# Unused TensorE products in two waits of a fused perceiver layer

**Profile.** How to read it: one execution, slowest core, us unless ns; L and a number is a source line. 1 busy time by engine, 2 the same in 40 slices (tenths; PEclk the granted TensorE clock), 3 DMA queues, 4 the chain that set the end, 5 groups by cost and what they waited for, 6 DMA issues and landing times. The chain is left out here.

```text
span 342.8 us, 8453 instructions
## 1 busy us (share of the span) xinstructions
PE 237.6 (69%) x3499; PEld 138.4 (40%) x3499; DVE 247.8 (72%) x681; ACT 101.1 (29%) x205; POOL 81.7 (24%) x69
## 2 busy tenths in 40 slices
PE   0300288836768887885987887999986895299771
PEld 0300134523364543462544564656554531065440
DVE  5988899495956788848698659798898862547143
ACT  1000056243424544426444227244433100000100
POOL 9700292053112441016320016140110000100000
PEclk9999998869969999598999899999999555559987
DMA  6600000046002832004340029460430064000000
GB/s 199 264 1 0 0 1 2 2 48 69 8 5 30 84 39 21 2 2 44 42 46 0 3 77 361 52 62 2 153 149 2 3 179 120 0 0 2 0 2 15
DMA packets 74786, 17.92 MB, mean 52 GB/s; under 512 B 72774, under 2 KB 73094, under 8 KB 73980
## 3 DMA queue, kind: packets, MB, share of 16 engines
q1 hardware_dynamic: 74076, 13.77, 21.5%
q10 hardware_dynamic: 672, 3.60, 2.8%
HBM read 12.69 MB, written 0.13 MB: 37 GB/s over the span
## 5 line engine op out<-in xcount | busy, mean ns | idle before, releaser
L1463 PE MATMUL v_ps<-qc,wv 128*128 128x512 f16 (+2 forms) x216 | 54.1, 380 | 5.9 <-DVE vt L977 4.7
L977 DVE STREAM_TRANSPOSE vt<-v_ps 128x512 f32<-128x512 f32 (+2 forms) x72 | 43.9, 641 | 7.0 <-PE v_ps L1463 6.4
L1489 PEld LDWEIGHTS z_ps<-px,vt 128*32 128x32 f32 (+1 forms) x1376 | 33.0, 133 | 25.7 <-issue 24.4
L1489 PE MATMUL z_ps<-px,vt 128*32 128x30 f32 (+1 forms) x1376 | 38.2, 217 | 4.4 <-ACT gc L597 2.0
L500 POOL TENSOR_TENSOR md<-mx,cst 128x440 f32<-128x440 f32 (+1 forms) x16 | 19.2, 1197 | 89.5 <-DVE mx L990 89.5
L397 POOL TENSOR_TENSOR qc<-fs,f 128x1320 f16<-128x1320 f32 (+1 forms) x12 | 30.0, 2503 | 35.1 <-DVE qc L1006 35.1
L641 ACT ACTIVATE px<-pn,cst 128x440 f32<-128x440 f32 (+1 forms) x48 | 27.9, 648 | 22.0 <-DVE pn L1030 22.0
L1463 PEld LDWEIGHTS v_ps<-qc,wv 128*128 128x128 bf16 x216 | 18.2, 102 | 24.6 <-DVE vt L977 7.5
L1427 PE MATMUL s_ps<-qc,qbd 128*128 128x30 f16 x688 | 19.8, 176 | 8.2 <-DVE qbd L1020 5.5
L1427 PEld LDWEIGHTS s_ps<-qc,qbd 128*128 128x128 f16 x688 | 18.9, 96 | 13.7 <-issue 12.8
L988 DVE SCALAR_TENSOR_TENSOR sc<-s_ps,cst,sc 128x440 f32<-128x440 f32 (+1 forms) x32 | 21.1, 659 | 3.9 <-ACT sc L615 3.0
(11 more groups left out here) (278 smaller groups left out, 406.3 us busy)
## 6 DMA issues: line engine op xcount, KB each, us to landing
qbd<-qc SPq DMA_DIRECT2D x36, 88.0 KB, 3.8
gate_sb<-in_gate SPq DMA_DIRECT2D x1, 2496.0 KB, 8.8
qbd<-in_up SPq DMA_DIRECT2D x1, 2496.0 KB, 10.7
oh<-in_fuse ACTq DMA_DIRECT2D x1, 1792.0 KB, 7.0
qbd<-qc SPq DMA_DIRECT2D x16, 80.0 KB, 3.3
oh<-in_moe ACTq DMA_DIRECT2D x1, 1024.0 KB, 9.4
vt<-in_ffn2a SPq DMA_DIRECT2D x1, 1024.0 KB, 5.4
vt<-in_ffn2a SPq DMA_DIRECT2D x1, 896.0 KB, 9.5
```

The costliest lines, as they stand in the source:

```text
L977: v.transpose(view(vt, 0, P, at, [[oc, n], [1, SLOT]]), v_ps[:, (c % 2) * 512:(c % 2) * 512 + n * SLOT]).then_inc(vt_ready, 1)
L1463: last = mm(v_ps[:, (c % 2) * 512:(c % 2) * 512 + n * SLOT], wv[:, w:w + P], qc[:, o:o + n * SLOT], start=part == 0, stop=part == 2)
L1489: last = mm(z_ps[p0:p0 + oc, o:o + PB * K], w, px[:, a:a + PB * K], start=True, stop=True)
```

**Timings so far.**

- median of 3: 342.26 us
- lowest, highest: 341.12, 345.19 us
- the profiled execution: 344.6 us, its span 342.8 us
- TensorE busy: 237.6 us (69%), 3499 matmuls
- VectorE busy: 247.8 us (72%)
- mean granted TensorE clock: 0.873

**Computes.**

```python
x = x + xattn(ctx_4096, layernorm(x), ...)      # W_lin1/2, W_conv1/2/3
x = x + attn(layernorm(x), ...)                 # up, gate, fuse, then the feed-forward:
#   ffn_out = silu(h @ ffn_gate_w.T) * (h @ ffn_up_w.T) @ ffn_down_w.T
x = x + ffn(layernorm(x), ...)                  # the MoE:
#   h = relu(layernorm(xf @ gw1.T + gb1) * ln_gamma + ln_beta); gates = h @ gw2.T + gb2
#   top-2 of 8 experts; out = xf @ weight.T + lora(xf)
```

**Modification.** Ahead of the wait for `xn_ready` TensorE multiplies `rhs2` 18 times by 128 of its own columns, into `banks[6]`; ahead of the wait for `xn2_ready` it does so 9 times. Each product has 128 rows, 128 weight columns and 512 moving columns. Nothing reads the results. The first 18 wait for all logarithms (`log_ready`), which read `banks[6]`.

```diff
--- before.py
+++ after.py
@@ -1602,6 +1602,13 @@
                     conv3(0, [0, 1, 2])
                     conv3(1, [0, 1])
             conv3(1, [2]).then_inc(h3_ready, 1)
+            def idle_products(n):
+
+                for i in range(n):
+                    mm(banks[6], rhs2[:, 0:P], rhs2[:, :], start=True, stop=True)
+
+            pe.wait_ge(log_ready, STEPS)
+            idle_products(18)
             pe.wait_ge(xn_ready, 1)
             for k in range(NK):
                 last = pe.transpose(banks[2][:, k * T:(k + 1) * T], h3[:, k * P:(k + 1) * P], id_sb[0:T, 0:T])
@@ -1669,6 +1676,7 @@
             pe.wait_ge(ld_down, 80)
             down(0)
             down(1).then_inc(y_ready, 1)
+            idle_products(9)
             pe.wait_ge(xn2_ready, 1)
             for k in range(NK):
                 last = pe.transpose(v_ps[:, k * T:(k + 1) * T], xn2[:, k * P:(k + 1) * P], id_sb[0:T, 0:T])
```

**After the run.** New time over old: 0.9894, so faster.

| | before | after |
|---|---|---|
| median | 342.28 us | 338.79 us |
| lowest, highest | 340.73, 346.08 us | 336.25, 342.33 us |
| the profiled execution, its span | 344.6, 342.8 us | 339.63, 337.8 us |
| mean granted clock | 0.873 | 0.888 |

The ratio is 0.9894, with a 95% interval of 0.9858 to 0.9931: faster by 1.06%, or 2.4 to 4.9 us of 342.28.

A forecast was written before the change was run, and what follows sets the result against it. One chain of dependent work sets the end, running through TensorE at half clock behind its wait. Gains of 2.1 + 1.6 + 0.8 less 0.3 make 4.2 us (1.2%): 338.2 us, 8 in 10 between 336.3 and 341.4.

The forecast's parts named there:

- the waits were free: TensorE's waits of 6.6 us before the feed-forward stage and 2.9 us before the MoE take in the unused products.
- What the full clock gives back: Feed-forward stage at full instead of half clock: about 2.1 us from projections and transposes, about 1.6 us from first 16 gate products.
- The charge for running over the wait: Ahead of the feed-forward stage, the 18 products end between 1 us early and 0.7 us late; 0.3 us charged.
- The MoE: Ahead of the MoE, nine products cost nothing; without the clock's fall the first MoE product, 2.05 us, saves about 0.8 us.
- The sum: Whole kernel: 2.1 + 1.6 + 0.8 - 0.3 = 4.2 us gained, 1.2%.
- the first and third term: About 2.1 us gained in projections and transposes ahead of the feed-forward, and about 0.8 us in the first MoE product.
- The other side: Unused products don't raise the clock before the projections, or it falls again in them; transposes start 1.1 us late: 343.3 us.
- The second half of that rival: The clock falls again in the projections' narrow matmuls, 64 columns each, so little comes back: 343.3 us.

**Why the prediction was right.**

**The main cause.** The kernel was faster by 1.06% (338.79 against 342.28 us) because TensorE's granted clock rose from half to full speed inside unused products, before the feed-forward stage, and no longer 8 us into it. With the 18 products ahead of that stage alone the kernel took 339.07 us against 341.58 us of before on that chip (ratio 0.9897, 0.9822 to 0.9971), and in the traces the stage took 20.75 us against 24.25 us. With the same number of products on a 32 x 32 corner of the array the engine was as busy, the clock stayed at 0.50 through them and the projections, and nothing was gained: 343.32 us (1.0025, 0.9978 to 1.0072).

**That the waits were free.** The prediction took the wait of 6.6 us ahead of the feed-forward stage and the one of 2.9 us ahead of the MoE as room for unused work. After the change 0.4 and 0.9 us of them were left, and the time from the last conv products to the transposes was 8.52 us in both kernels. With 36 products in the first wait it was 11.86 us, so beyond the room the products do cost.

**What the full clock gives back.** The prediction forecast 2.1 us for the transposes and the up and gate projections of the side branch; in the chain of dependent work they went from 0.70 and 3.68 us to 0.47 and 2.00 us, 1.9 us. It forecast 1.6 us for the first 16 gate products; they went from 4.33 to 2.73 us in the chain, 1.6 us. It also held that TensorE stays the bound of that stage once it is faster. It does: no wait of TensorE appears between the projections and the stage's output in the profile after.

**The charge for running over the wait.** The prediction took the clock to rise 3 to 7 us into the 18 products and the last one to end between 1 us early and 0.7 us late, and charged 0.3 us. In the profiled execution, as in that of the kernel with the 18 alone, the term was zero: the clock rose about 4.5 us after the first product and the last one ended 0.4 us before the rows were ready. This term missed as a whole, though it is small. Whether it is also zero in the executions that were not profiled, no trace shows.

**The MoE.** The prediction forecast 0.8 us from keeping the clock high through the first MoE product. That product went from 2.07 to 1.31 us in the chain, and the stage from 15.98 to 15.31 us, 0.67 us. With the 9 products alone the stage took 15.32 us; the kernel then took 340.92 us against 341.58 us, too close to before to carry this on the times alone. What the nine are worth depends on when the clock would have fallen without them: it fell during that product in three of the four traces without them (the kernel before, 18 products alone, 36 products) and only after it in the fourth (18 small products), and in neither of the two traces with them.

**The sum.** 4.2 us were forecast: 2.1 + 1.6 + 0.8 - 0.3. The traces give 48.75 - 44.58 = 4.17 us between the last conv products and the end; the medians give 3.5 us (2.4 to 4.9). The mechanism was right, but that the sum fits the traces this closely is luck in part: the first and third term were 0.2 and 0.1 us too high, and the charge of 0.3 us made up for them. The two profiled spans differ by 5.0 us, and 0.82 us of that lies ahead of the change, where the two kernels are the same.

**The other side.** The prediction named as the strongest way to a slower kernel that the unused products would not raise the clock, at 343.3 us. The run with products on the corner of the array is that case, and it took 343.32 us. That the two figures meet is luck: the forecast was 1.1 us over 342.26 us, and on the chip of this run before took 341.58 us. By the stages the loss was 1.8 us: 1.11 us from the delayed transposes, as forecast, and 0.94 us because the clock then rose later in the stage than before, less 0.26 us in the MoE. The second half of that rival, that the clock falls again in the narrow 64-column projections, didn't happen in the three traces with 18 or more full products.

**What to carry to other kernels.**

Read the granted clock stage by stage, and look for a stretch in which TensorE is the bound right behind a wait for other engines: half-clock time there is what can be won (here 3.68 us of projections became 2.00 us). Products that nobody reads, on the whole array, can raise the clock ahead of it at no cost, if they end before the data come; count them by both paces (here 0.43 us each at half clock, about 0.22 us at full), since once the wait is full each one more delays the chain by its whole length (18 more: 3.81 us of work, 3.3 us of delay). Expect the gain of the half-clock stretch alone, here 1%, and tell it from the stages of the traces, as the run-to-run spread of 5 us hides it in single times.

**What the runs showed of the hardware.**

Busy and granted full clock are not the same: 7.70 us of back-to-back 32 x 32 products left the clock at 0.50, as did ten conv products of that shape in the kernel before (276.8 to 285.8 us), while 128 x 128 products raised it 4.5 us after the first. The moment of a rise or fall is not tied to the program alone: the same MoE code met a fall at 327.6 us before, with the first MoE product at 327.2 us, and in the run with small products none until that product was done (it took 1.30 us, no unused products ahead of it). In that run the clock was also full from 269 to 275 us, where before it was at half, and the last conv pair began at 286.89 us instead of 290.58 us with the same code ahead of it. That hid in its span (340.9 us) the 1.8 us that the stages show as lost; cutting the chain at fixed points brought them out.
